# Statistics of the first normalisations taken for all tokens at the start, and the turn of y moved ahead of the recurrence's last sums

## The chip, the cores and the metric

One NeuronCore of a Trainium2 chip (trn2). The metric is the device time of one execution in microseconds (us); the median of several runs counts. PE is TensorE, DVE VectorE, ACT ScalarE, POOL GpSimd, SP the SyncE queue, which issues the DMAs here.

## What is computed

One layer of a small language model over 8 sequences of 2048 tokens with 64 features. The token encoder gives `h`; then (cut from the reference, with `_layernorm` twice on the way into the attention, once outside it and once as its own first step):

```python
h = _L0_tok_ref(x, ...)                                   # encoder: DFT features, matmul, norm, gelu, matmul
h = h + _L0_attn_ref(_layernorm(h, axis=-1), ...)         # fast-weight attention
h = h + _L0_ffn_ref(_layernorm(h, axis=-1), ...)          # 16 experts, 2 per token, and a norm

def _layernorm(x, axis=-1, eps=1e-05):
    m = jnp.mean(x, axis=axis, keepdims=True)
    v = jnp.var(x, axis=axis, keepdims=True)
    return (x - m) / jnp.sqrt(v + eps)

def _fast_rnn_forward(x, slow_W, out_W, ln_g, ln_b):
    o = layer_norm(x, ln_g, ln_b)                         # the second norm, of the normed x
    ...                                                   # q, k, v, rk, rv, beta, rbeta from o
    # per step of the scan, over the 8 sequences in turn:
    # q_rec = softmax(h); R = R + (bt * (vt - R kt)) kt^T; h = zt + R q_rec
    return x + out
```

The reshape in the attention makes the 8 sequences the steps of the scan (8 steps) and the 2048 tokens its batch.

## The kernel before, in words

The 2048 token positions are cut into 16 tiles of 128, one position to a partition; each tile holds the 8 sequences, so 8 steps of the recurrence run per tile. `h_all` holds all tiles in SBUF. The encoder fills `h_all` first, in pairs of tiles. Then each engine runs one hand-ordered instruction stream over the tiles, with semaphores between the streams. The first and last iterations are written out; the middle ones are a hardware loop of each engine (`Fori`, DVE L1004, PE L1324, ACT L1543).

A tile t takes part in several iterations: `front(t)` (L637) makes its two first norms, two iterations ahead; `elu`, the grams and the values are prepared one iteration ahead; iteration t runs the recurrence; the norm behind the attention (`back`, L875), the gates (L886) and the experts run in iteration t + 1; the last norm (`tail`, L941) in iteration t + 2.

DVE's iteration (L961) runs in this order: `tail(t - 2)` woven with `mix` and `dot`, `back(t - 1)` woven with `delta`, `rk_prep`, `gates(t - 1)` woven with `rk_sum`, two steps of `elu(t + 1)`, `init`, `r_dot`, `r_delta`, and then the recurrence. `weave` and the loop at L989 interleave generators: each step of the first half of the heads (`rec(t, 0)`) is followed by one of the second half and by one of `front(t + 2)`. A stage waits for its own last step (`settle`, L134) before it issues the next.

`front` (L637) takes mean and variance of a tile with `norm` (L517: two reductions and two wide steps of 512 elements per partition, and small ones), a reciprocal root by Newton steps (`rsqrt`, L542, 11 small steps), the second norm's scale from the first one's variance (again 11), and writes `onorm` and adds the normed value to `h_all`: 35 instructions. It runs for 14 tiles inside the recurrence loop, for the tiles 0 and 1 at the start, one after the other.

In a step i of the recurrence (L1227 on PE, L826 on DVE, L1511 on ACT): DVE multiplies (`zprod` L819, `prod` L858), PE sums the products over the earlier steps with identity matmuls into `h_ps` (L1223), DVE takes the maximum and subtracts it (`hmax` L867, `eh` L870), ACT takes the exponent (L1521) and copies hs (L1524). Beside this, PE runs one slot of the experts of tile t - 1 per step and prepares values and grams of tile t + 1. The grams go through DRAM (`move_grams`, SP, L430 and L436); the ACT copies of a gram unit wait until the unit before has been moved.

The experts' output of tile t - 1 stands in `y_ps` with features on the partitions. ACT copies it (`y_taken`, L1484), PE turns it (`y_turned`, L1292), and DVE's `tail` (L945) reads it. Both calls stand at the end of an iteration, behind the recurrence. The next iteration's first PE work is `h_turned` (L1183: the hs of all steps turned; L1195: the projection into `vec_ps`, for which `back` waits).

At the start, `elu(0)` (L659, four wide steps and a small one) follows `front(1)`; ACT's copies of the third and fourth key pair wait for its first and second step, and PE's grams for the fourth (`gram_of`, L1144).

Of the kernel before, what the change touches and what calls it, by code (L numbers as in the profile page):

```python
# [17 lines left out]
P = 128  # L18
ROWS, T = 8, 2048
NT = T // P  # L20
# [69 lines left out]
def ring_order(back, own, ahead):  # L90
# [7 lines left out]

STEPS = dict(setup=20 + RSQRT + ROWS + 8, encode=9 + RSQRT, front=NORM + 6 + RSQRT, mix=6, dots=2, elu=5, rkprep=2, rksum=4, rdots=15,
             back=NORM + 2, gates=19, init=2, delta=14, rdelta=13, rec0=74, rec1=74, tail=NORM + 5)


# [79 lines left out]
def build(nc, x, freq, tw1, tb1, tgam, tbet, tw2, tb2, slow, outw, lng, lnb, gw, gate_bias, fw1, fb1, fw2, fb2,  # L184
          fgam, fbet, dft_d, phase_d, ident_d, rank_d, out):
    ctx = ExitStack()
    with ctx:
        def sb(name, shape, dt=F32):
            return ctx.enter_context(nc.sbuf_tensor(name, shape, dt))
# [74 lines left out]
        xf = sb("xf", [P, ROWS, D])  # L264
        xT = sb("xT", [P, 512])
        lg = sb("lg", [P, 6, ROWS, E])
        gt = sb("gt", [P, 8, ROWS])
        g = sb("g", [P, E, GROUPS, GROWS])
        gT = sb("gT", [P, P])
# [99 lines left out]
        def of_tile(t):  # L369
            return h_all[:, bass.ds(t, 1)].rearrange("p a b d -> p (a b) d")  # L370
# [127 lines left out]
        def _(dve):  # L498
            V = nc.vector

            def stage(name, t):
                return Stage(dve, v_did[name], name, t)

            def over_d(y, n=D):
                return y.unsqueeze(2).broadcast_to([P, ROWS, n])

            def run(steps):
                for _ in steps:
                    pass
# [124 lines left out]
            dve.wait_ge(token_stored, NT)  # L634


            def front(t):  # L637
                a = stage("front", t)
                yield from norm(a, of_tile(t))
                a.did(V.tensor_tensor(sqr[:], cen[:], over_d(st[:, 3]), ALU.mult))  # L640

                a.did(V.tensor_tensor(st[:, 4], st[:, 2], st[:, 3], ALU.mult))
                yield
                a.settle()
                a.did(V.tensor_tensor(st[:, 4], st[:, 4], st[:, 3], ALU.mult))
                yield
                a.settle()
                a.did(V.tensor_scalar(st[:, 1], st[:, 4], EPS, None, ALU.add))
                yield
                a.settle()  # L650
                yield from rsqrt(a, st[:, 5], st[:, 1], st[:, 0])

                if not is_first(t):
                    dve.wait_ge(ring_full, fill(t - 2, "oT") + 1)
                a.did(V.tensor_tensor(onorm[:], sqr[:], over_d(st[:, 5]), ALU.mult))
                a.did(V.tensor_tensor(of_tile(t), of_tile(t), sqr[:], ALU.add))
                a.close()

# [337 lines left out]
                run(after)  # L996

            V.memset(kqT[:, :, :, 0, :], 1.0).then_inc(ones_set, 1)
            run(front(0))
            run(front(1))  # L1000
            run(elu(0))
            iteration(0)
            iteration(1)
            with dve.Fori(2, NT - 2) as t:  # L1004
# [10 lines left out]
        def _(pe):  # L1015
# [203 lines left out]
            def recurrence(t, last):  # L1219

                def summed(half, src, m, last):
                    for j in range(m):
                        mm = T_.matmul(h_ps[half][:, 0:HH * DH], ident[:], src[:, half * HH:(half + 1) * HH, j, :],  # L1223
                                       start=(j == 0 and not last), stop=(j == m - 1 and last), skip_group_check=True)
                    return mm

                for i in range(ROWS):  # L1227
                    for half in range(2):

                        pe.wait_ge(v_did[f"rec{half}"], t * STEPS[f"rec{half}"] + REC_Z(i))  # L1230
                        wait(pe, hs_copied[half], t * ROWS + i)
                        summed(half, zprod, i + 1, False).then_inc(z_summed[half], 1)
                    if not last:
                        for what, k in BESIDE[i]:
                            if what == "gram":
                                ahead(t + 1, what, k)
                    for half in range(2):
                        pe.wait_ge(v_did[f"rec{half}"], t * STEPS[f"rec{half}"] + REC_P2(i))
                        summed(half, prod, i + 1, True).then_inc(h_summed[half], 1)
                    if not is_first(t):  # L1240
                        experts(t - 1, *slots_beside(i))
                    if not last:
                        for what, k in BESIDE[i]:
                            if what != "gram":
                                ahead(t + 1, what, k)
# [49 lines left out]
            def iteration(t):  # L1295
                first, last = is_first(t), isinstance(t, int) and t == NT - 1
                if not first:
                    h_turned(t - 1)
                for i in range(ROWS // 2):
                    pair(t, "rk", i, RKC)  # L1300
                if not last:
                    o_turned(t + 1)
                    for p in range(2):
                        keys(t + 1, p)
                if not first:
                    gate_logits(t - 1)
                if not last:
                    for p in range(2, 4):
                        keys(t + 1, p)
                if not first:  # L1310
                    experts(t - 1, 0, FFN_BEFORE)
                recurrence(t, last)
                if not first:
                    y_turned(t - 1)

            pe.wait_ge(slow_sorted, SORTS)
            o_turned(0)
# [16 lines left out]
        def _(act):  # L1334
# [146 lines left out]
            def y_taken(t):  # L1481

                act.wait_ge(l2_done, t * E + E)
                S.copy(ysb[:], y_ps[:]).then_inc(y_copied, 1)  # L1484

            def iteration(t):
# [24 lines left out]
                for i in range(ROWS):  # L1511
                    if not last:
                        for what, k in BESIDE[i]:
                            if what == "gram":
                                ahead_taken(t + 1, what, k)
                    for half in range(2):
                        if i < ROWS - 1:

                            act.wait_ge(v_did[f"rec{half}"], t * STEPS[f"rec{half}"] + REC_EXP(i))
                            part = eh[:, half * HH:(half + 1) * HH]  # L1520
                            S.activation(part, part, ACT.Exp).then_inc(h_exp, 1)  # L1521
                        else:
                            act.wait_ge(h_summed[half], t * ROWS + ROWS)
                        S.copy(hs[:, i, half * HH:(half + 1) * HH],  # L1524
                               h_ps[half][:, 0:HH * DH].rearrange("p (h d) -> p h d", h=HH)).then_inc(hs_copied[half], 1)
                    if not first:
                        experts(t - 1, *slots_beside(i))
                    if not last:
                        for what, k in BESIDE[i]:
                            if what != "gram":  # L1530
                                ahead_taken(t + 1, what, k)
                if not first:
                    y_taken(t - 1)

            act.wait_ge(slow_sorted, SORTS)
            o_taken(0)
# [55 lines left out]
```

## Time and profile before

| | |
|---|---|
| median of 3 runs | 2781.18 us (2780.07 to 2790.58) |
| the profiled execution's own time | 2799.92 us |
| its span, first to last instruction | 2798.0 us |
| busy PE, DVE, ACT, POOL | 1962.4, 2305.6, 900.4, 377.7 us |
| mean granted clock of TensorE | 0.817 of full speed |

All durations come from the one profiled execution. A timeline row gives the start in us from the span's start, the duration, the engine, the line of the kernel, the operation with tiles and sizes and, in brackets, how long the engine idled before and what released it. A row with "x2" merges neighbouring instructions of one kind, and its duration runs to the end of the last.

### The profile page before, as it was taken

What the parts mean: (1) busy time and instruction counts of PE and PEld (TensorE: products, weight loads), DVE (VectorE), ACT (ScalarE), POOL (GpSimd) and SP (SyncE); (2) the same over time, 40 slices, a digit from 0 to 9 for tenths busy, and PEclk for the clock granted to TensorE, in tenths of its full rate; (3) what the DMA queues carried; (4) which work ended last, traced back from release to release, by engine and by line L of the source; (5) the groups of instructions that cost most, each with busy time, mean ns of one, the idle gap of its engine ahead of it and who ended that gap; (6) DMA issues with size and microseconds to landing.
All of it is one profiled execution on the core that took longest, in us unless ns stands there. A gap on an engine that the chain in (4) does not pass through costs nothing.

```text
span 2798.0 us, 42675 instructions
## 1 busy us (share of the span) xinstructions
PE 1962.4 (70%) x13746; PEld 1204.3 (43%) x13746; DVE 2305.6 (82%) x5152; ACT 900.4 (32%) x1920; POOL 377.7 (13%) x261
## 2 busy tenths in 40 slices
PE   1784376858685867768685858778686858686665
PEld 1452262626354443526263534536263534535251
DVE  0473889899898989888898989798888979798971
ACT  0343223333342323233333424232333324242212
POOL 0000002020120303020201102030202102030302
PEclk9895597979696988879697979688696969788787
DMA  3000002021111202020211111020201101020202
GB/s 74 0 0 8 8 16 61 16 54 28 32 39 28 51 16 64 19 61 21 54 28 32 40 35 44 15 64 19 61 21 47 35 25 44 14 65 17 65 1 69
DMA packets 101067, 97.36 MB, mean 35 GB/s; under 512 B 38878, under 2 KB 67839, under 8 KB 100609
## 3 DMA queue, kind: packets, MB, share of 16 engines
q1 hardware_dynamic: 100834, 94.33, 13.1%
q8 instruction: 137, 2.24, 0.3%
q14 instruction: 96, 0.79, 0.1%
HBM read 80.64 MB, written 13.63 MB: 34 GB/s over the span
## 4 chain that ended last, share of the span: by engine, by line
DVE 53%; PE 23%; issue 13%; ACT 6%; SPq 3%; DMA 1%; DVEq 0%; POOL 0%; ACTq 0%; POOLq 0%
PE h_ps L1223 6%; DVE prod L839 6%; DVE hs L755 6%; DVE zprod L819 5%; DVE rdots L759 5%; DVE qd L843 4%; DVE prod L858 4%; PE ring_ps L1096 3%; DVE hs L795 2%; SPq L383 2%; PE ring_ps L1128 2%; PE vec_ps L1195 2%; PE l_pair L1266 2%; PE y_ps L1280 1%; PE ring_ps L1183 1%
## 5 line engine op out<-in xcount | busy, mean ns | idle before, releaser
L487 POOL TENSOR_TENSOR gx<-xT,gb 128x512 f32<-128x512 f32 x256 | 377.0, 1475 | 2400.6 <-DMA gb<-g_rows 1798.2
L1223 PE MATMUL h_ps<-prod,ident 128*128 128x128 f32 x2304 | 323.5, 300 | 160.5 <-DVE prod L858 160.5
L1266 PE MATMUL l_pair<-gx,w 64*128 64x512 f32 x1024 | 325.9, 713 | 104.5 <-POOL gx L487 60.0
L1223 PEld LDWEIGHTS h_ps<-prod,ident 128*128 128x128 f32 x2304 | 300.5, 211 | 184.5 <-DVE prod L858 181.8
L1479 ACT ACTIVATE hT<-l_pair 128x1024 f32<-128x1024 f32 x256 | 263.3, 1028 | 301.7 <-PE l_pair L1266 301.6
L1223 PE MATMUL h_ps<-zprod,ident 128*128 128x128 f32 x2304 | 304.3, 288 | 29.6 <-DVE zprod L819 26.4
L1223 PEld LDWEIGHTS h_ps<-zprod,ident 128*128 128x128 f32 x2304 | 278.9, 199 | 85.2 <-issue 45.5
L1280 PE MATMUL y_ps<-hT,w 128*64 128x512 f32 x1024 | 290.8, 648 | 0.1
L839 DVE TENSOR_TENSOR prod<-rk,eh 128x384 f32<-128x384 f32 (+6 forms) x224 | 237.6, 1102 | 15.0 <-ACT eh L1521 13.4
L1096 PE MATMUL ring_ps<-slowT,oT 64*128 64x256 f32 (+1 forms) x768 | 203.6, 496 | 65.3 <-ACT v L1401 38.0
L1266 PEld LDWEIGHTS l_pair<-gx,w 64*128 64x128 f32 x1024 | 89.2, 204 | 267.8 <-issue 225.4
L843 DVE TENSOR_REDUCE qd<-prod 128x12 f32<-128x384 f32 (+6 forms) x224 | 201.9, 942 | 0.0
L819 DVE TENSOR_TENSOR zprod<-dots,u 128x128 f32<-128x128 f32 (+7 forms) x256 | 198.6, 815 | 2.9 <-PE h_ps L1223 1.3
L1521 ACT ACTIVATE eh<-eh 128x128 f32<-128x128 f32 x224 | 69.6, 311 | 400.8 <-DVE eh L870 399.2
L1128 PE MATMUL ring_ps<-oT,slowT 64*128 64x512 f32 x256 | 125.2, 1071 | 100.2 <-ACT kqT L1424 78.3
L1096 PEld LDWEIGHTS ring_ps<-slowT,oT 64*128 64x128 f32 x768 | 109.8, 223 | 183.1 <-issue 79.8
L858 DVE TENSOR_TENSOR prod<-ru,qd 128x128 f32<-128x128 f32 (+7 forms) x256 | 183.2, 757 | 0.0
L755 DVE TENSOR_TENSOR hs<-rk 128x1792 f32<-128x1792 f32 (+6 forms) x112 | 166.8, 1489 | 4.9
L1436 ACT COPY exT<-l_pair 128x512 f32<-128x512 f32 x128 | 68.7, 589 | 233.4 <-DMA gram_rows<-exT 151.3
L759 DVE TENSOR_REDUCE rdots<-hs 128x56 f32<-128x1792 f32 (+6 forms) x112 | 136.6, 1220 | 3.8
L1280 PEld LDWEIGHTS y_ps<-hT,w 128*64 128x64 f32 x1024 | 52.2, 139 | 201.6 <-issue 198.8
L945 DVE TENSOR_TENSOR cen<-y_ps,xf 128x512 f32<-128x512 f32 x16 | 11.1, 692 | 133.0 <-PE y_ps L1292 133.0
(194 smaller groups left out, 2946.6 us busy)
## 6 DMA issues: line engine op xcount, KB each, us to landing
gb<-g_rows SPq DMA_DIRECT2D x256, 256.0 KB, 3.9
gram_rows<-exT SPq DMA_DIRECT2D x512, 16.0 KB, 1.8
raw<-gram_rows SPq DMA_DIRECT2D x128, 64.0 KB, 2.3
out_h<-h_all SPq DMA_DIRECT2D x16, 256.0 KB, 2.8
kqT<-in_dft SPq DMA_DIRECT2D x1, 1536.0 KB
w<-in_L_ffn_w SPq DMA_DIRECT2D x3, 512.0 KB
g_rows<-gT SPq DMA_DIRECT2D x16, 64.0 KB, 1.5
prod<-in_phase SPq DMA_DIRECT2D x1, 873.0 KB
```

The costliest lines, as they stand in the source:

```text
L487: pool.tensor_tensor(gx[e % 2][:], xT[:], gb[slot][:, e % CHUNK, :], ALU.mult).then_inc(gx_ready, 1)
L755: a.did(V.tensor_tensor(rprod[:, :, 0:m, :], rk[:, :, i + 2:, :], rk[:, :, i + 1:i + 2, :].broadcast_to([P, H, m, DH]), ALU.mult))
L759: a.did(V.tensor_reduce(rdots[:, :, i, i + 1:], rprod[:, :, 0:m, :], AX, ALU.add))
L819: a.did(V.tensor_tensor(zprod[:, hh, 0:m, :], dots[:, hh, 0:m, ROWS + i].unsqueeze(3).broadcast_to([P, HH, m, DH]), u[:, hh, 0:m, :], ALU. ...
L839: a.did(V.tensor_tensor(p_[:, :, 0:m + 1, :], rk[:, hh, 0:m + 1, :], eh_.unsqueeze(2).broadcast_to([P, HH, m + 1, DH]), ALU.mult))
L843: a.did(V.tensor_reduce(qd_[:, :, 0:m + 1], p_[:, :, 0:m + 1, :], AX, ALU.add))
L858: a.did(V.tensor_tensor(p_[:, :, 0:m, :], ru[:, hh, 0:m, :], qd_[:, :, 1:m + 1].unsqueeze(3).broadcast_to([P, HH, m, DH]), ALU.mult))
L1096: return T_.matmul(ps[:, at:at + n], oT[half:half + D, r // 2, :], slowT[half:half + D, c0:c0 + n], start=True, stop=True)
L1223: mm = T_.matmul(h_ps[half][:, 0:HH * DH], ident[:], src[:, half * HH:(half + 1) * HH, j, :], start=(j == 0 and not last), stop=(j == m - ...
L1266: mm = T_.matmul(l1_ps[a], w1[rows, e, :], gx[e % 2][rows, :], start=True, stop=True)
L1280: mm = T_.matmul(y_ps[a * D:(a + 1) * D, :], w2[:, e, :], hT[e % 2][:, a, :], start=(e == 0), stop=(e == E - 1), skip_group_check=True)
L1479: S.activation(hT[e % 2][:], l1_pair[:], ACT.Relu).then_inc(hT_ready, 1)
```

## The change

`token_stats` is new: it takes mean and variance of several tiles at once (four at a time: two reductions and two wide steps of up to 2048 elements per partition, and one small step), then both reciprocal roots for all of these tiles in steps of up to 112 elements. It runs once for the tiles 0 and 1, ahead of `front(0)`, and once for the other 14, woven into `elu(0)` with four of its steps behind each step of `elu`; what is left of it runs after `elu(0)`. `front` then keeps four wide steps: subtract the mean, times the first scale, times the second scale, and the addition to `h_all`. Temporaries lie in `zprod` and `lg`, which are free then.

On PE and ACT `y_turned(t - 1)` and `y_taken(t - 1)` move from behind the recurrence into its last step (i = 7): on PE between the sums of the z products and the sums of the last products, on ACT ahead of the last hs copies.

```diff
+STAT_TILES = 4
+FIRST_STATS = 2
+def stat_steps(tiles):
+    return 5 * -(-tiles // STAT_TILES) + 5 + 2 * RSQRT
...
-... front=NORM + 6 + RSQRT, ...
+... front=4, stats0=stat_steps(FIRST_STATS), stats1=stat_steps(NT - FIRST_STATS), ...
...
+            def token_stats(name, lo, hi):
+                a = stage(name, 0)
+                for at in range(lo, hi, STAT_TILES):
+                    n = min(STAT_TILES, hi - at) * ROWS
+                    src = h_all[:, at:at + n // ROWS].rearrange("p t b d -> p (t b) d")
+                    some = slice(at * ROWS, at * ROWS + n)
+                    centred = zprod[:]...
+                    a.did(V.tensor_reduce(mean_all[:, some], src, AX, ALU.add))
+                    yield
+                    a.settle()
+                    a.did(V.tensor_scalar(mean_all[:, some], mean_all[:, some], 1.0 / D, None, ALU.mult))
...
+                    a.did(V.tensor_tensor(centred, src, mean_all[:, some].unsqueeze(2).broadcast_to([P, n, D]), ALU.subtract))
...
+                    a.did(V.tensor_tensor(centred, centred, centred, ALU.mult))
...
+                    a.did(V.tensor_reduce(var_all[:, some], centred, AX, ALU.add))
...
+                a.did(V.tensor_scalar(var, var, 1.0 / D, None, ALU.mult))
...
+                a.did(V.tensor_scalar(x, var, EPS, None, ALU.add))
...
+                yield from rsqrt(a, one, x, t)
+                a.did(V.tensor_tensor(var, var, one, ALU.mult))
...
+                a.did(V.tensor_tensor(var, var, one, ALU.mult))
...
+                a.did(V.tensor_scalar(x, var, EPS, None, ALU.add))
...
+                yield from rsqrt(a, two, x, t)
+                a.close()
             def front(t):
                 a = stage("front", t)
-                yield from norm(a, of_tile(t))
-                a.did(V.tensor_tensor(sqr[:], cen[:], over_d(st[:, 3]), ALU.mult))
-                a.did(V.tensor_tensor(st[:, 4], st[:, 2], st[:, 3], ALU.mult))
...
-                yield from rsqrt(a, st[:, 5], st[:, 1], st[:, 0])
+                def of(y):
+                    return over_d(y[:, bass.ds(t * ROWS, ROWS)])
+                a.did(V.tensor_tensor(cen[:], of_tile(t), of(mean_all), ALU.subtract))
+                yield
+                a.settle()
+                a.did(V.tensor_tensor(sqr[:], cen[:], of(scale_all[:, 0]), ALU.mult))
+                yield
+                a.settle()
                 if not is_first(t):
                     dve.wait_ge(ring_full, fill(t - 2, "oT") + 1)
-                a.did(V.tensor_tensor(onorm[:], sqr[:], over_d(st[:, 5]), ALU.mult))
+                a.did(V.tensor_tensor(onorm[:], sqr[:], of(scale_all[:, 1]), ALU.mult))
+                yield
                 a.did(V.tensor_tensor(of_tile(t), of_tile(t), sqr[:], ALU.add))
                 a.close()
...
+            run(token_stats("stats0", 0, FIRST_STATS))
             run(front(0))
             run(front(1))
-            run(elu(0))
+            stats = token_stats("stats1", FIRST_STATS, NT)
+            weave(elu(0), stats, 4)
+            run(stats)
             iteration(0)
...
# PE, recurrence, step i:
+                    if i == ROWS - 1 and not is_first(t):
+                        y_turned(t - 1)
                     for half in range(2):
                         pe.wait_ge(v_did[f"rec{half}"], t * STEPS[f"rec{half}"] + REC_P2(i))
                         summed(half, prod, i + 1, True).then_inc(h_summed[half], 1)
...
                 recurrence(t, last)
-                if not first:
-                    y_turned(t - 1)
...
# ACT, step i:
+                    if i == ROWS - 1 and not first:
+                        y_taken(t - 1)
                     for half in range(2):
...
-                if not first:
-                    y_taken(t - 1)
```

## Rows read from the trace of the kernel before

**Rows 1.** The page, busy time of each engine, with share and instructions.
```profile
PE 1962.4 (70%) x13746; PEld 1204.3 (43%) x13746; DVE 2305.6 (82%) x5152; ACT 900.4 (32%) x1920; POOL 377.7 (13%) x261
```

**Rows 2.** Waits of the whole span: waiter, releaser, us in total, times, longest.
```profile
DVE cen L945 <- PE y_ps L1292: 133.0, 16, 52.5
...
DVE hb L879 <- PE vec_ps L1195: 13.0, 8, 7.2
```

**Rows 3.** Timeline of DVE at ends of tiles (columns as told above).
```profile
556.44 0.69 DVE L945 TENSOR_TENSOR cen<-y_ps,xf 128x512 f32<-128x512 f32 x1 [5.92 <-PE y_ps L1292]
...
1621.16 2.35 DVE L858 TENSOR_TENSOR prod<-ru,qd 128x1024 f32<-128x1024 f32 x2
1627.81 0.69 DVE L945 TENSOR_TENSOR cen<-y_ps,xf 128x512 f32<-128x512 f32 x1 [4.30 <-PE y_ps L1292]
...
1780.61 0.69 DVE L945 TENSOR_TENSOR cen<-y_ps,xf 128x512 f32<-128x512 f32 x1 [7.03 <-PE y_ps L1292]
...
2560.11 0.69 DVE L945 TENSOR_TENSOR cen<-y_ps,xf 128x512 f32<-128x512 f32 x1 [4.39 <-PE y_ps L1292]
```

**Rows 4.** Timeline of PE at the end of the tile of 1547.
```profile
1615.52 3.84 PE L1223 MATMUL h_ps<-zprod,ident 128*128 128x128 f32 x32
1622.43 3.84 PE L1223 MATMUL h_ps<-prod,ident 128*128 128x128 f32 x32 [3.07 <-DVE prod L858]
1627.11 0.66 PE L1292 MATMUL y_ps<-ident,gx 128*128 128x128 f32 x4 [0.84 <-ACT gx L1484]
...
1631.10 3.43 PE L1183 MATMUL ring_ps<-ident,hs 128*128 128x128 f32 x16 [3.33 <-issue]
```

**Rows 5.** Queue instructions of three lines there: ns min/median/max, first and last start.
```profile
L1238 PEldq ALU_OP  x2: 32/32/32, 1606.4 to 1617.2; - x2
...
L1004 DVEq COMPARE_BRANCH  x1: 56/56/56, 1623.8 to 1623.8; - x1
L1004 DVEq FUSED_REGOPS  x1: 51/51/51, 1626.5 to 1626.5; - x1
...
L1324 PEldq COMPARE_BRANCH  x1: 3486/3486/3486, 1627.2 to 1627.2; - x1
```

**Rows 6.** Timeline of ACT there.
```profile
1615.61 1.07 ACT L1442 COPY rv<-ring_ps 128x512 f32<-128x512 f32 x2 [0.71 <-PE ring_ps L1096]
```

**Rows 7.** Timeline of all engines at the start.
```profile
206.98 0.63 DVE L519 TENSOR_REDUCE st<-h_all 128x8 f32<-128x512 f32 x1
...
216.69 0.68 DVE L656 TENSOR_TENSOR h_all<-h_all,sqr 128x512 f32<-128x512 f32 x1
...
223.18 0.62 ACT L1424 ACTIVATE kqT<-ring_ps 128x512 f32<-128x512 f32 x1
...
227.89 2.36 DVE L666 SCALAR_TENSOR_TENSOR kqT<-exT,kqT 128x1024 f32<-128x1024 f32 x2
...
244.15 0.48 PE L1159 MATMUL l_pair<-kqT 32*64 32x128 f32 x2 [0.77 <-ACT rv L1442]
...
297.65 2.29 DVE L726 TENSOR_TENSOR rk<-rk,rkm 128x2048 f32<-128x2048 f32 x1
```

**Rows 8.** Timeline of DVE in two recurrences, with front (1547) and without (2483).
```profile
1547.91 1.57 DVE L819 TENSOR_TENSOR zprod<-dots,u 128x128 f32<-128x128 f32 x2
...
1556.70 0.47 DVE L870 TENSOR_TENSOR eh<-h_ps,hmax 128x128 f32<-128x128 f32 x2
...
2483.08 1.61 DVE L819 TENSOR_TENSOR zprod<-dots,u 128x128 f32<-128x128 f32 x2
...
2488.88 0.47 DVE L870 TENSOR_TENSOR eh<-h_ps,hmax 128x128 f32<-128x128 f32 x2
...
2553.36 2.35 DVE L858 TENSOR_TENSOR prod<-ru,qd 128x1024 f32<-128x1024 f32 x2
```

**Rows 9.** Busy time by stretch: window, length, engines (instructions), granted clock, DMA share, GB/s.
```profile
1478.10:1627.81 149.71, 109.50 (x825) 66.40 (x825) 138.83 (x309) 52.90 (x114) 24.05 (x16) 0.86 0.15 39
...
1939.00:2095.65 156.65, 117.16 (x825) 71.45 (x825) 138.75 (x308) 52.90 (x114) 23.73 (x16) 0.80 0.14 37
```

## Prediction: the working, made before the changed kernel was seen

> **What bounds the kernel now.** I read the busy shares first. DVE is busy 82% of the span, PE 70%, ACT 32% [rows 1], so the order of DVE's work sets the length, and a PE or ACT saving counts only where DVE waits for it. Then the list of waits: DVE waits 133.0 us for the turned y, sixteen times [rows 2]; the last of these, 52.5 us, is the end of the kernel, where everything is serial. That leaves 80.5 us at fifteen ends of tiles. Then the timeline there. The recurrence's last products end at 1621.16 + 2.35 = 1623.51, and DVE starts the tail at 1627.81, 4.30 us later [rows 3]. In this gap PE sums the products, ACT copies hs and then y, PE turns y [rows 4]. The gap is 4.30 at five of the eleven returns of DVE's loop and 5.8 to 7.0 at the other six (7.03 at 1780.61), where PE ran at the low clock. Next I looked at what comes last after that: `back` (L879) waits for PE's `vec_ps` at eight tiles of sixteen, 13.0 us in all [rows 2], and elsewhere only for the tail. So PE is close behind, and a tail that starts earlier meets `vec_full` next. Last the queues' own rows: both engines pay for the jump back. On PE the branch itself lasts 3.49 us; on DVE the branch is at 1623.8 and the body's first register step at 1626.5 [rows 5]. DVE's jump is hidden inside the y wait today.
>
> **y ahead of the last sums.** Removed from the path: the ACT copy (0.6), its hand-over (0.84) and the turn (0.66) [rows 4], 1.5 us seen from PE (end of sums 1626.27 to end of turn 1627.77). The same four transposes and one copy run earlier, and I cost them at nothing. Cover on ACT: its last job before is the copy of rv, done at 1616.68 [rows 6], so y is copied by about 1617.3. Cover on PE: the z sums end at 1615.52 + 3.84 = 1619.36, the turn takes 0.66, and the last product sums start at 1622.43 only because DVE's product arrives then [rows 4]: 2.4 us to spare. Were this cover gone, each tile would pay up to the 0.6 + 0.66. Behind the new wait on PE stand these last sums, for which ACT's hs copy and the next tile wait; behind ACT's new wait the same hs copy.
>
> Where the stall goes: DVE's jump comes out of its cover. From the last product's end at 1623.51 to 1626.5 are 3.0 us [rows 3, 5]; with the register steps I take 3.15. The tail so starts 4.30 - 3.15 = 1.15 earlier at five returns and 5.9 - 3.15 = 2.75 earlier at six. Does `vec_full` follow? PE's sequencer runs ahead of its matmuls: it computes the wait for the last sums at 1617.2, 2.2 us before the z sums end [rows 4, 5]. Its branch, which today is at 1627.2 behind the y wait, can then go at about 1626.27 - 2.2 = 1624.1, and `h_turned` comes 3 us earlier; if it only moves with the sums' end, 1.5 us. I take 3: rows show the running ahead. Then DVE's 2.75 is paid in full, and the sum is 5 x 1.15 + 6 x 2.75 = 22 us (with 1.5: 5 x 1.15 + 6 x 1.5 = 15).
>
> The Trainium skill ("Runtime: NRT & Kernel Launch", Instruction fetch mechanics) speaks against this part: a taken branch to a place outside the two pages held stalls for a fetch. This trace has the stall, 2.7 us on DVE from branch to first step [rows 5]. Without such a stall the eleven tails would gain 3 us each (PE's limit), 33 us in place of 22; I go by the rows.
>
> Four tails have no return of DVE's loop before them. The first gains its whole 5.92 [rows 3]: neither engine jumps there, so PE is far ahead of `back`. The tail of 2409 still has PE's return, 3. The two last have 4.39 and more [rows 3]; PE has no jump there, 4.4 each. Sum 17.7, and the part gives 22 + 18 = 40 us (33 to 45).
>
> **Front without its statistics.** `front` shrinks from 35 instructions to 4 in 14 tiles. But these steps lie between the recurrence's, and what they cost must be read there. The kernel has its own experiment: iterations 14 and 15 have no front. In the tile of 1547 the first exponent's input is done 1556.70 + 0.47 - 1547.91 = 9.26 us after the first z product; without front 2488.88 + 0.47 - 2483.08 = 6.27 [rows 8]. The whole recurrence takes 1623.51 - 1547.91 = 75.60 with it [rows 3, 8] and 2553.36 + 2.35 - 2483.08 = 72.63 without [rows 8]. So all of front costs 3.0 us, all of it before the first exponent; the 29 later steps are free, since PE's sums, or ACT behind the gram transfers, come last there. Now the new front puts its four 512-wide steps in exactly that stretch, where today four wide and two narrow ones stand. A wide step is 0.68 long [rows 7] and blocks the next for some 0.6: 2.4 of the 3.0 stay. I take 0.5 us per tile, 14 x 0.5 = 7 us. Bounds: nothing, if the freed slots fall into waits or under POOL's multiplications; 3.0 x 14 = 42, were the four steps free, which I hold for far off, as wide steps in that stretch do cost. `front`'s wait for the turn of `oT` moves from its 34th step to its third; PE turns `oT` in the first part of the iteration, some 50 us before, so I cost it at nothing.
>
> **Statistics at the start.** Today front(0) runs from 206.98 to 216.69 + 0.68 = 217.37 [rows 7]: 7 wide steps of 0.7 and 28 narrow ones of 0.2. New: `stats0` has 4 steps of 1024 elements (half of 2.29 [rows 7] and a little, 1.25), and 28 narrow ones, 10.6 us; front(0) then four wide, 2.8. It ends at 220.4: PE's `o_turned`, the keys and ACT's copies come 3.0 later, and the first key pair is copied at 223.18 + 0.62 + 3.0 = 226.8 in place of 223.8; front(1) is short and hidden. Then `elu(0)`: between its four steps of 1.2 (two take 2.36 [rows 7]) the weave puts three lots of four statistics steps, each three of 2048 elements (2.29 [rows 7]) and a narrow one, 7.1. The fourth elu step ends at 226.8 + 4 x 1.2 + 3 x 7.1 = 252.9. PE's first gram needs it and begins at 244.15 today, when it is ready for it [rows 7]: +8.8. The grams, SP's row transfers and DVE's first mix are a chain behind it, so the whole later kernel moves by 9 us. The other 21 us of the statistics lie in DVE's wait for these transfers. Bounds: 3, if the grams were not held by elu (they are, by PE's wait for 4 steps); 12, with 10% on each wide step.
>
> **Sum.** +9 - 40 - 7 = -38 us on the profiled execution's own 2799.92 (span 2798.0). The median of the runs is 2781.18, 19 us less; a tile at the low clock takes 157, at the high one 150 [rows 9], so some 2.7 tiles more run high there, and such a tile gains 1.6 less: 4 us. So 2781.18 - 34 = 2747.
>
> **Rivals.**
> - Moved, not removed: PE's branch waits for the sums and front gives nothing. y: 15 + 5.9 + 1.5 + 8.8 = 31; both sorts of tile then gain nearly alike, so the 4 us fall away: 9 - 31 = -22, 2759. For it: `back` already waits for PE at half of the tiles [rows 2]. Against: the sequencer's head start [rows 5].
> - DVE's return gets cheap. The body has 309 engine instructions a tile [rows 9] plus register steps; it loses 31 and their waits. If it then fits what is held, the 11 us above are gained as well: 2736. The Trainium skill's rule on two pages (same section) would give this where the body lies within them. Against: no row shows where the body lies, and PE's return is as dear as DVE's [rows 5].
> - Clock. PE's granted clock averages 0.86 in a tile of 149.7 and 0.80 in one of 156.7 [rows 9], 7 us. The edit fills PE's idle ahead of the last sums and shortens it after: four tiles more at the high level give 2719, three more at the low level 2768.
> - Slower: the y wait in front of the last sums holds them. Its place is PE's queue; it decides from a turn later than 2.4 us beyond today's estimate, costs each tile the excess, and from 2.4 + 34/15 = 4.7 us late the gain is gone; at 6 us late on 15 tiles the time is 2801. Against: the rv copy ends 5.7 us before the sums start [rows 4, 6].
> - The change doesn't do what it says: the statistics are only moved to the start, where they cost 9; that is the first rival's half.
>
> **How the numbers follow.** Forecast 2747, chance 0.45; moved 0.2; cheap return 0.08; clock up 0.12, clock down 0.12; slower 0.03. A measurement of this kernel can tell about 0.5% (14 us) from no change. Faster by more: all of the forecast, the cheap return and the clock up, three quarters of "moved" and half of "clock down", 0.85, less something for what I did not see: 0.82. Same 0.14, slower 0.04. The range reaches from the clock-up case to beyond "moved" and "clock down": 2716 to 2771.
>
> **What would show it.** In the changed kernel DVE's idle before the tail should be near 3.1 us at the loop's returns, with the branch still 2.7 us ahead of the first step, and near zero at the first tail; `vec_full` should end few waits of `back`; PE's branch should lie before the end of the last sums; the first exponent's input should come 8.5 to 9 us after the first z product; the first gram should start near 253. It would be wrong if the y turn ended the wait of the last sums, if the tiles' clock changed, or if the grams at the start were held by something else.

## The result, and the profile after

The changed kernel takes **2709.75 us** (median; 2696.79 to 2718.66), the kernel before 2785.88 beside it: a ratio of 0.972, 95% interval [0.967, 0.977], 76 us less. Forecast were 34 us less and a range from 2716 to 2771; the time lies 6 us below its lower end. The profiled execution has a span of 2706.4, 91.6 less than before.

Summed from the timeline of DVE, tile by tile:

| us | before | after | difference | predicted |
|---|---|---|---|---|
| first z product | 332.1 | 339.7 | +7.6 | +9 |
| idle ahead of the 15 tails in the loop and behind it | 80.5 | 35.6 | -44.9 | -40 |
| idle ahead of the last tail, at the kernel's end | 52.5 | 51.0 | -1.4 | 0 |
| from a tail to the next first z product, 14 tiles | 1011.0 | 978.6 | -32.4 | 0 |
| recurrences, 16 | 1214.7 | 1192.7 | -22.0 | -7 |

The other 1.5 us are the last tile's `back` (26.1, now 27.7). The profiled execution of before took 2799.92 us, 14 us more than the median, so these differences add up to more than the 76 us. So the start and the idle before the tails came nearly as worked out; what is missing stands in the two last rows.

The page, busy time of each engine: DVE has lost 417 instructions and 14 us of work, and its share has risen from 82% to 85% [rows 1].

```profile
PE 1887.0 (70%) x13746; PEld 1151.9 (43%) x13746; DVE 2291.5 (85%) x4735; ACT 899.5 (33%) x1920; POOL 393.8 (15%) x261
```

The list of waits of the changed kernel (waiter, releaser, us in total, times, longest):

```profile
DVE cen L998 <- PE y_ps L1350: 51.0, 1, 51.0
...
DVE cen L998 <- issue: 35.1, 12, 3.3
...
DVE lg L944 <- PE vec_ps L1268: 25.3, 7, 6.1
...
PE ring_ps L1239 <- issue: 17.6, 9, 2.1
...
DVE hb L932 <- PE vec_ps L1251: 10.0, 3, 7.1
```

and two rows of the same list of the kernel before, which the prediction did not use:

```profile
DVE lg L891 <- PE vec_ps L1212: 59.6, 13, 6.1
...
PE ring_ps L1183 <- issue: 39.7, 12, 3.6
```

The y wait is gone but for the end of the kernel, against 133.0 us in sixteen [rows 2]; in its place stand pauses with nothing to wait for ("issue"): eleven of some 3.2 us, which are DVE's return, and 0.27 us at the first tail. `back` waits less, 10.0 against 13.0 [rows 2]. But a third wait has shrunk as well: DVE's wait for the **gate logits** (L891, now L944), from 59.6 us to 25.3. And PE's own idle ahead of `h_turned`, the first work behind its return, is 2.0 us in the mean where it was 3.3 (17.6 / 9 and 39.7 / 12); at three more returns ACT's hs copy ends a shorter one, and over all twelve it is 1.6 us.

The timeline of DVE in the changed kernel: the first tail, and the end of the tile of 1066:

```profile
554.16 0.69 DVE L998 TENSOR_TENSOR cen<-y_ps,xf 128x512 f32<-128x512 f32 x1 [0.27 <-issue]
...
1139.09 2.35 DVE L911 TENSOR_TENSOR prod<-ru,qd 128x1024 f32<-128x1024 f32 x2
...
1144.56 0.69 DVE L998 TENSOR_TENSOR cen<-y_ps,xf 128x512 f32<-128x512 f32 x1 [3.11 <-issue]
...
1157.05 0.69 DVE L932 TENSOR_TENSOR hb<-h_all,vec_ps 128x512 f32<-128x512 f32 x1 [0.24 <-DVE h_all L1011]
...
1170.56 0.29 DVE L944 COPY lg<-vec_ps 128x128 f32<-128x128 f32 x1
```

PE there:

```profile
1137.12 0.60 PE L1350 MATMUL y_ps<-ident,gx 128*128 128x128 f32 x4
1140.36 3.84 PE L1279 MATMUL h_ps<-prod,ident 128*128 128x128 f32 x32 [2.64 <-DVE prod L911]
1146.11 1.09 PE L1239 MATMUL ring_ps<-ident,hs 128*128 128x128 f32 x8 [1.91 <-issue]
...
1149.35 3.78 PE L1251 MATMUL vec_ps<-outT,ru 128*128 128x64 f32 x32 [0.77 <-ACT ru L1514]
```

The turn of y ends at 1137.72, 2.64 us before the last sums start, and these still wait for DVE's product, as in [rows 4]. `h_turned` begins 1.9 us behind the sums' end; in rows 4 it is 4.8. The queues' rows of the two loop lines show why:

```profile
L1060 DVEq COMPARE_BRANCH  x1: 63/63/63, 1141.7 to 1141.7; - x1
L1060 DVEq FUSED_REGOPS  x1: 51/51/51, 1144.5 to 1144.5; - x1
...
L1380 PEldq COMPARE_BRANCH  x1: 3592/3592/3592, 1142.1 to 1142.1; - x1
```

PE's branch is as long as before (3.49 in rows 5) but starts at 1142.1, 2.1 us before the sums end at 1144.20. DVE's takes 2.8 us from the branch to the body's first step, now in the open. The Trainium skill ("Runtime: NRT & Kernel Launch", Instruction fetch mechanics) has a taken branch out of the two pages held stall for a fetch; both rows agree as far as the stall goes, and that it is a fetch no run here shows.

Last, the granted clock. Windows of the two kernels (length, busy us of PE, PEld, DVE, ACT and POOL with instructions, granted clock, DMA share, GB/s): first the sums and the turn of y, then PE's idle at the return, then `h_turned` with `vec_ps`. Before, at the tail of 1163.94:

```profile
1158.50:1163.91 5.41, 4.49 (x36) 4.07 (x36) 1.14 (x2) 1.02 (x3) 0.00 (x0) 1.00 0.01 3
1163.91:1167.49 3.58, 0.00 (x0) 0.00 (x1) 3.52 (x9) 0.00 (x0) 0.00 (x0) 0.97 0.02 5
1167.49:1176.83 9.34, 8.57 (x50) 7.87 (x50) 7.99 (x23) 2.34 (x4) 0.00 (x0) 0.68 0.01 2
```

After, at the tail of 1144.56:

```profile
1137.12:1144.20 7.08, 4.44 (x38) 4.01 (x36) 4.32 (x11) 0.27 (x1) 0.00 (x0) 1.00 0.01 3
1144.20:1146.11 1.91, 0.00 (x0) 0.01 (x1) 1.52 (x4) 0.27 (x1) 0.00 (x0) 1.00 0.02 4
1146.11:1153.13 7.02, 6.01 (x50) 5.41 (x50) 6.68 (x21) 2.15 (x4) 0.00 (x0) 1.00 0.01 2
```

Behind the 3.58 us of idle PE's clock falls to the 1.2 GHz level for a part of the fifty matmuls (0.68 in the mean), and they take 9.34 us; behind 1.91 us it stays at 2.4 GHz and they take 7.02. The Trainium skill ("TensorE: Matmul & The Clock Gate", the section on HAM oscillation) has PE's clock fall when PE idles too long between bursts of work; these rows agree, and the change shortens just such an idle, but e7 and e10 below show the clock fall behind a short idle too. DVE takes the gate logits 32.0 us behind the tail in the tile before (1195.95), after a wait of 5.63, and 26.0 us in the one after (1170.56), without a wait.

A short fall does no such harm: the 12 us behind the tail of 1013.52 have a mean clock of 0.86, and the logits come after 26.0 us. What tells the tiles apart is the clock further on, from 12 to 16.5 us behind the tail's start. The two windows below show it in the kernel before, behind the tail of 1013.52 and behind that of 1163.94 (logits after 32.0 us):

```profile
1025.52:1030.02 4.50, 2.60 (x16) 1.79 (x16) 4.00 (x12) 2.92 (x5) 0.00 (x0) 1.00 0.01 2
1175.94:1180.44 4.50, 3.84 (x16) 2.84 (x17) 3.45 (x10) 1.08 (x2) 0.00 (x0) 0.50 0.01 2
```

From the second to the thirteenth tail this clock is either 1.00 or at most 0.58, in these two kernels and in all experiments below. Where it is 1.00 the logits come 25.4 to 28.1 us behind the tail (two tiles of e5 apart), elsewhere after 28.7 us or more; the second kind is called late here. Before, nine of the twelve tiles are late and take 73.8 us from the tail to the next first z product, the three others 70.0; after, four are late (72.4) and eight not (69.4). Five fewer late tiles at 3.8 us are some 19 of the 32.4 us, an estimate from these means. What makes a tile late is not shown: PE's idle at the return is 3.1 to 3.6 us for both kinds before, and 0.4 to 2.1 us for both after.

### The profile page after: what moved, and what is told of

It reads as the page before. It is cut to its first block and busy times, and to the rows that moved or that the text cites. A ratio compares the mean times of both kernels' runs of the same rounds, so it can differ in the third digit from the quotient of the medians.

```text
span 2706.4 us, 41936 instructions
## 1 busy us (share of the span) xinstructions
PE 1887.0 (70%) x13746; PEld 1151.9 (43%) x13746; DVE 2291.5 (85%) x4735; ACT 899.5 (33%) x1920; POOL 393.8 (15%) x261
## 5 line engine op out<-in xcount | busy, mean ns | idle before, releaser
L499 POOL TENSOR_TENSOR gx<-xT,gb 128x512 f32<-128x512 f32 x256 | 393.1, 1538 | 2292.9 <-DMA gb<-g_rows 1720.0
L1279 PE MATMUL h_ps<-prod,ident 128*128 128x128 f32 x2304 | 310.7, 293 | 165.4 <-DVE prod L911 165.3
L1279 PEld LDWEIGHTS h_ps<-prod,ident 128*128 128x128 f32 x2304 | 286.4, 203 | 192.2 <-DVE prod L911 189.7
L1279 PE MATMUL h_ps<-zprod,ident 128*128 128x128 f32 x2304 | 292.2, 281 | 27.7 <-DVE zprod L872 26.4
L1279 PEld LDWEIGHTS h_ps<-zprod,ident 128*128 128x128 f32 x2304 | 268.1, 192 | 78.7 <-issue 41.6
L892 DVE TENSOR_TENSOR prod<-rk,eh 128x384 f32<-128x384 f32 (+6 forms) x224 | 253.7, 1174 | 35.7 <-ACT eh L1579 35.7
L1152 PE MATMUL ring_ps<-slowT,oT 64*128 64x256 f32 (+1 forms) x768 | 188.9, 462 | 48.7 <-ACT v L1457 21.3
L1184 PE MATMUL ring_ps<-oT,slowT 64*128 64x512 f32 x256 | 117.2, 1005 | 100.0 <-ACT kqT L1480 78.3
L808 DVE TENSOR_TENSOR hs<-rk 128x1792 f32<-128x1792 f32 (+6 forms) x112 | 159.6, 1425 | 4.9
L1273 PE MATMUL ring_ps<-ident,g 128*128 128x128 f32 x16 | 7.5, 472 | 159.9 <-DVE g L989 159.9
```

What stands on the lines that cost most here:

```text
L499: pool.tensor_tensor(gx[e % 2][:], xT[:], gb[slot][:, e % CHUNK, :], ALU.mult).then_inc(gx_ready, 1)
L808: a.did(V.tensor_tensor(rprod[:, :, 0:m, :], rk[:, :, i + 2:, :], rk[:, :, i + 1:i + 2, :].broadcast_to([P, H, m, DH]), ALU.mult))
L892: a.did(V.tensor_tensor(p_[:, :, 0:m + 1, :], rk[:, hh, 0:m + 1, :], eh_.unsqueeze(2).broadcast_to([P, HH, m + 1, DH]), ALU.mult))
L1152: return T_.matmul(ps[:, at:at + n], oT[half:half + D, r // 2, :], slowT[half:half + D, c0:c0 + n], start=True, stop=True)
```

## The experiments

**Theory A**: the earlier y lets PE branch ahead of the sums' end, PE's idle at its return gets shorter, the granted clock behind it stays up, and DVE waits less for the gate logits. **Theory B**: only what the prediction worked out happens (DVE's earlier tail, `vec_full` 3 us earlier), and the shorter front carries the rest. Ratios below are to the kernel before on the same chip. In the table "idle" is PE's idle ahead of `h_turned` (mean of the rows "issue"), "clock" the granted clock in the 12 us behind the tail's start (mean of the twelve tails from the second to the thirteenth), "logits" the time from the tail's start to the copy of the gate logits (mean of 14 tiles), "late" the number of late tiles among those twelve, each from the kernel's own profiled execution.

| kernel | idle | clock | logits | late | ratio, 95% interval |
|---|---|---|---|---|---|
| before | 3.3 | 0.78 | 29.8 | 9 | |
| changed | 2.0 | 0.91 | 27.3 | 4 | 0.972 [0.967, 0.977] |
| e1 y part alone | 2.0 | 0.96 | 26.5 | 2 | 0.971 [0.967, 0.975] |
| e2 statistics alone | 3.5 | 0.68 | 30.4 | 8 | 1.001 [0.999, 1.003] |
| e3 before, 16 idle transposes at the return | 1.9 | 0.92 | 27.5 | 3 | 0.988 [0.985, 0.992] |
| e4 changed, elu first | 2.0 | 0.96 | 26.4 | 1 | 0.968 [0.963, 0.973] |
| e5 changed, PE's end late | 3.4 | 0.81 | 31.6 | 7 | 0.990 [0.986, 0.994] |
| e6 before, 16 idle transposes elsewhere | 3.3 | 0.73 | 30.6 | 10 | 1.006 [1.003, 1.009] |
| e7 e4 with 8 idle transposes | 1.8 | 0.87 | 29.1 | 7 | 0.973 [0.967, 0.978] |
| e8 e2 with e3's transposes | 1.9 | 0.98 | 26.5 | 1 | 0.988 [0.982, 0.994] |
| e9 as e3, 8 | 2.6 | 0.78 | 29.5 | 6 | 1.003 [0.998, 1.007] |
| e10 as e3, 32 | 2.0 | 0.80 | 34.1 | 12 | 1.019 [1.009, 1.028] |

**e1 and e2, one part each.** e1 is the kernel before with `y_turned` and `y_taken` moved ahead of the last sums; e2 is the changed kernel with both put back:

```diff
-                    if i == ROWS - 1 and not is_first(t):
-                        y_turned(t - 1)
...
                 recurrence(t, last)
+                if not first:
+                    y_turned(t - 1)
```

> Only the turn of y is moved ahead of the last sums; the statistics stay in front. Theory A (TensorE's pause at its loop's return decides the clock of the stretch behind it): the whole surprise belongs to this half, so the time falls by some 72 us, to about 2714, DVE waits at the tails for 3.1 us at the returns, its wait for the gate logits falls from 59.6 us to about 25, and the first 12 us behind a tail's start show a granted clock near 0.9 in place of 0.78. Theory B (my prediction's own terms, the rest from the shorter front): only the 40 us forecast for this part, about 2746.

> Only the statistics are moved; y is copied and turned behind the recurrence as before. The start is some 8 us later and the recurrences of 14 tiles are 0.7 us shorter. Theory A: 8 - 10 = -2 us, no difference that can be told, about 2784, with the granted clock and the wait for the gate logits as before. Theory B: the shorter front carries the rest of the gain, some 40 us: about 2745.

Measured: 2713.54 and 2794.5. The whole gain is the y part's; the statistics' part makes no difference that shows. In e2 the recurrences are 18 us shorter all the same (1196.5 in place of 1214.7); the idle ahead of the tails is 6 us longer (86.7), the first z product 4 us later, and the clock behind the tail lower.

**e3, the clock without the change.** Sixteen transposes of the identity into a bank that is free, behind the turn of y, so that PE works while its sequencer branches:

```diff
                 if not first:
                     y_turned(t - 1)
+                    pe.wait_ge(hs_copied[0], t * ROWS + ROWS)
+                    for _ in range(16):
+                        T_.transpose(h_ps[0][:, 0:P], ident[:], ident[:])
```

> The kernel before, with 16 transposes of the identity into a bank that is free then, issued by TensorE behind the turn of y in each iteration. They run while its branch is under way, in an idle stretch of 3.3 us, and nobody waits for them. Theory A: the clock of the stretch behind the return rises from 0.78 toward 0.9, the wait for the gate logits falls, and the time falls by 25 to 35 us, to about 2755. Theory B, and any theory in which the order or the earlier start matters: no gain, 2786 or a little more.

Measured: 2758.22. DVE's y wait is not shorter (140.3 us), `h_turned` no earlier, and still 34 us are gained on that chip (before: 2792.6). Windows of the tail of 1008.85 (turn and transposes with the sums; idle; `h_turned` and `vec_ps`):

```profile
1001.85:1010.56 8.71, 7.87 (x52) 7.44 (x52) 2.75 (x5) 1.02 (x3) 0.00 (x0) 0.80 0.02 4
1010.56:1012.32 1.76, 0.00 (x0) 0.01 (x1) 1.76 (x6) 0.00 (x0) 0.00 (x0) 1.00 0.00 0
1012.32:1019.34 7.02, 6.01 (x50) 5.41 (x50) 6.51 (x22) 2.15 (x4) 0.00 (x0) 1.00 0.02 5
```

The idle is 1.76 us, and the fifty matmuls take the 7.02 us that they take in the changed kernel.

**e4, elu ahead of the statistics.**

```diff
-            weave(elu(0), stats, 4)
+            run(elu(0))
```

> The changed kernel, but the statistics of the other 14 tiles run behind elu(0) in place of between its steps. They then take about 42 us from some 241 to 283, and the first transfers are awaited until 290, so they are hidden whole. The first gram starts at 246.8 (in place of 252.3), all later work is 5.5 us earlier: about 2704. If the statistics were held up there or held up others, the first mix would start later than 290.

Measured: 2704.48. PE's wait of 6.43 us for `elu` ahead of the first gram, which the changed kernel has, is gone, and the first z product comes at 334.95 in place of 339.66: so much of the later start is the weave's. In time e4 can't be told from the changed kernel.

**e5, PE late again, y still early.** The changed kernel with an idle copy and turn at the end of PE's iteration, where y's own stood:

```diff
                 recurrence(t, last)
+                if not first:
+                    pe.wait_ge(y_again, t)
+                    pe.wait_ge(hs_copied[0], t * ROWS + ROWS)
+                    for q in range(GROWS):
+                        T_.transpose(h_ps[0][:, q * P:(q + 1) * P], ysb[:, q * P:(q + 1) * P], ident[:])
...
+                if not first:
+                    S.copy(ysb[:], vec_ps[:]).then_inc(y_again, 1)
```

> The changed kernel, but PE ends each iteration as it did before: behind the last sums ACT makes one more 128x512 copy (of vec_ps, into ysb) and PE waits for it and turns it into a bank that nobody reads, and only then goes to its loop's branch. y itself stays turned early, so DVE's tail starts as early as in the changed kernel. Theory A (PE's pause sets the granted clock behind it, and with it the wait for the gate logits): h_turned starts some 4.8 us after the sums' end as before, the clock in the first 12 us behind the tail's start falls from 0.91 back toward 0.78, the copy of the gate logits falls back from 26 to 31 us behind the tail in most tiles, and the time rises by about 5 us at eight tiles, to about 2750 (2735 to 2765). Theory B (the gain is DVE's own earlier tail and the shorter front): PE's lateness of 2.9 us is covered by the 3.7 us between vec_full and its user, so the time stays at 2710 to 2722.

Measured: 2762.58, in A's range and far from B's. DVE's tails start as early as in the changed kernel (3.25 us in the row below), but the idle is 3.42 us, the clock behind it 0.68, and the logits come 34.5 us behind the tail. Windows and DVE's rows at the tail of 1454.70:

```profile
1450.37:1457.37 7.00, 6.08 (x36) 5.66 (x36) 3.72 (x7) 1.02 (x3) 0.00 (x0) 0.76 0.01 2
1457.37:1460.79 3.42, 0.01 (x2) 0.01 (x1) 3.42 (x10) 0.00 (x0) 0.00 (x0) 0.97 0.02 5
1460.79:1470.12 9.33, 8.56 (x50) 7.85 (x50) 5.44 (x18) 2.34 (x4) 0.00 (x0) 0.68 0.01 2
```

```profile
1454.70 0.69 DVE L999 TENSOR_TENSOR cen<-y_ps,xf 128x512 f32<-128x512 f32 x1 [3.25 <-issue]
...
1489.24 0.29 DVE L945 COPY lg<-vec_ps 128x128 f32<-128x128 f32 x1 [5.60 <-PE vec_ps L1269]
```

Lateness has a part in it, and e5 can't tell it from the clock: `back` waits 46.3 us here (10.0 in the changed kernel), the gate logits 59.2 (25.3), and e7 below has as many late tiles and takes 46 us less on the same chip, of which the earlier start of e4 explains some 5. But in three tiles of this run (tails 707.88, 855.23, 1763.33) the logits come at 27.0 to 27.4 although `h_turned` is late. The clock in the 12 us behind these tails is 0.86, as it is at 1454.70; the difference comes behind that, here at 707.88 and at 1454.70:

```profile
719.88:724.38 4.50, 3.65 (x26) 2.66 (x24) 4.01 (x12) 2.12 (x4) 0.00 (x0) 1.00 0.00 0
1466.70:1471.20 4.50, 4.50 (x26) 4.22 (x27) 1.16 (x4) 0.00 (x0) 0.00 (x0) 0.58 0.00 0
```

**e6, the same transposes in another place**: ahead of each recurrence, in the kernel before.

```diff
+                    for _ in range(16):
+                        T_.transpose(h_ps[0][:, 0:P], ident[:], ident[:])
                 recurrence(t, last)
```

> The kernel before with the same sixteen idle transposes as in e3_fill, but ahead of each iteration's recurrence in place of behind its y turn. They are added work that nobody waits for. Theory A: the pause at PE's return is as before, so the clock of 0.78 behind the tail stays, and with it the wait for the gate logits of some 60 us in all: 2785 to 2795, the kernel before within its measurement. A rival for e3_fill's gain (any added instructions move the loop body's place or keep the clock up wherever they stand) expects e3_fill's 2758 here too.

Measured: 2807.64 beside 2798.78, a little slower. So it's not the added work as such that gains in e3, but its place in the idle at the return.

**e7, a filler on top of the change**: e4 with eight transposes behind the last sums, without a wait.

```diff
                 recurrence(t, last)
+                if not first and not last:
+                    for _ in range(8):
+                        T_.transpose(vec_ps[:, 0:P], ident[:], ident[:])
```

> The changed kernel with elu(0) ahead of the statistics (as in e4_elu_first) and eight idle transposes behind the last sums of each iteration, into a bank that is free there, without a wait. Theory A: one or two tiles of twelve still fall to the low clock in e4_elu_first; the filler keeps them up, which is worth 4 to 5 us each; it makes h_turned 1.1 us later, inside the 3.7 us to its user. Expected 2700 (2692 to 2708). If the filler only delays PE: 2704 to 2720.

Measured: 2716.4 beside 2798.78; no better than the change. The idle is as short, yet the clock behind the tail fell below 0.7 in the second 6 us of six tiles of twelve. Against e4, on which it is built, the stretches from tail to first z product are 30 us longer (996.7, there 966.3), though the two intervals overlap. A's expectation missed here.

**e8, statistics with e3's filler**: e2 with e3's diff.

> The statistics part alone, with the filler of e3_fill. In e2_stats_only the recurrences were 1.5 us shorter and the time was unchanged, as the clock behind the tail was lower (0.66 to 0.70 in the first 12 us). Theory A: the filler lifts the clock, the 1 us a tile of the statistics comes out: 2758 of e3_fill less 12 to 18 and 4 to 8 more at the start, about 2750 (2742 to 2756). Rival (the statistics are worth nothing in the loop): 2762 to 2766, e3_fill and the later start.

Measured: 2756.2 beside 2798.78, the ratio of e3; the interval takes in both expectations. With the clock up in eleven tiles of twelve the tile takes 150 us, as in e3's good tiles: the recurrences are 1.5 us shorter, and in most tiles the first z product comes 2 us later behind the tail (70.0 against 68.0). The tiles of the kernel before that are not late have 70.0 as well. No wait is longer; most of the 2 us is in three of DVE's own steps (`hs`, L808), which take 1.68, 1.00 and 1.27 us behind the tail of 1009.81, where those of e3 behind 1008.85 take 0.96, 0.69 and 0.67. What lengthens them stays open. On the clock e8 is the cleanest run. `h_turned` comes 5.1 us behind the sums' end in the mean, no earlier than before, and in eleven of the twelve tiles DVE hardly waits for the logits:

```profile
1159.78 0.69 DVE L998 TENSOR_TENSOR cen<-y_ps,xf 128x512 f32<-128x512 f32 x1 [5.90 <-PE y_ps L1348]
...
1185.76 0.29 DVE L944 COPY lg<-vec_ps 128x128 f32<-128x128 f32 x1
```

**e9 and e10, the amount**: e3 with 8 and with 32 transposes.

> As e3_fill, with eight idle transposes in place of sixteen behind the y turn of the kernel before. In the profile of e3_fill PE's idle ahead of h_turned at the return is 1.76 us (3.3 before) and the clock in the first 6 us behind the tail's start 0.94 (0.77 before). Theory A (the length of the pause decides): eight cover about 1 us of the 3.3, the pause is near 2.4 us, the clock lies between, and so does the time: about 2775 (2765 to 2788). If it's the mere presence of work behind the turn: 2758 as e3_fill.

> As e3_fill, with thirty-two idle transposes. The pause at the return should be no shorter than in e3_fill (about 1.8 us), as PE's sequencer must hand out the transposes before it branches; h_turned comes some 2 us later. Theory A: the clock stays as high as in e3_fill, the wait for the gate logits stays short, but vec_full comes 1.3 to 2 us past the end of the tail, so that the gain shrinks by 15 to 20 us: about 2775. A theory by which more filler is always better expects 2750 or less; one by which PE's lateness alone counts, whatever the clock, expects 2815 (before plus 11 tiles of 2 us).

Measured: 2803.44 and 2854.93 beside 2804.94. Eight leave an idle of 2.6 us, and nothing is gained; e9's profiled execution, which has the six late tiles, took 2790.31 us and is among its fastest. Thirty-two leave one as short as in e3, and the kernel is slower than before. A's 2775 missed both times. In e10 `h_turned` comes 7.0 us behind the sums' end (5.2 in e3) and `back` waits 59.8 us (11.7), so lateness has a part here too. Windows of e10 at the tail of 1516.23:

```profile
1509.27:1519.69 10.42, 9.57 (x68) 9.15 (x68) 4.50 (x10) 1.02 (x3) 0.00 (x0) 0.84 0.01 3
1519.69:1521.42 1.73, 0.00 (x0) 0.00 (x1) 1.73 (x5) 0.00 (x0) 0.00 (x0) 1.00 0.00 0
1521.42:1532.50 11.08, 10.07 (x50) 9.32 (x50) 6.35 (x21) 2.25 (x4) 0.00 (x0) 0.57 0.01 3
```

The idle is 1.73 us and the clock falls behind it all the same, to 0.57. So A holds in its last half in every run (where the clock is still down 12 us behind the tail, the logits are late), but a short idle alone doesn't keep the clock up. What else decides where it falls stays open. Time and clock go together without any edit: of the executions of the kernel before on the chip of e5, one took 2763.0 us at a mean granted clock of 0.835 and one 2801.51 us at 0.813.

## Why the prediction was wrong, step by step

- **y ahead of the last sums, DVE's side: right.** At the eleven returns the idle ahead of the tail fell from 57.9 to 34.8 us, 23.1 (forecast 22); it is 3.1 to 3.3 us there, as worked out, and 0.27 at the first tail. The cover on PE and ACT held: the turn ended 2.64 us before the sums could start. At the end of the loop a term was small: the tail behind 2184 has no stall left (0.36) and gained 5.6 in place of 3, and the two last gained 10.6 in place of 8.8.
- **PE's branch ahead of the sums' end: right**, 2.1 us ahead, and `h_turned` 3.2 us earlier in the mean (4.8, now 1.6 behind the sums' end).
- **The step that failed** is what these 3 us do. The sum used them only to let `vec_full` follow ("Then DVE's 2.75 is paid in full, and the sum is 5 x 1.15 + 6 x 2.75 = 22 us"), and left the stretch behind `back` as it was. The trace of before has the wait for the gate logits, 59.6 us in thirteen, in that stretch, and the idle of 3.3 us ahead of low-clock matmuls; neither stood in the sum. From tail to first z product the tiles lost 32.4 us; in e1, the y part alone, 44.0 (1011.0 to 967.0). e5 keeps DVE's earlier tail and the shorter front and gives up these 3 us: 0.990, or 28 us of 2785.9. That this is near the forecast's 34 is chance, as `back` waits 46.3 us there. The prediction's last line names the sign that came: it would be wrong "if the tiles' clock changed".
- **The rival on the clock named the right thing**, at a chance of 0.12: four tiles more at the high level were to give 2719. In the changed kernel eight of twelve tiles take the logits by 26 to 28 us behind the tail, before three; five tiles more, at its 7 us each, give 2712. That this is 2 us from the measured time is partly luck, as the shorter recurrences stood in it with 7 us only. The tiles between the first and the thirteenth tail went from 154.4 to 147.9 us in the mean. The two levels lay in one trace, and I priced how many tiles change level without asking what makes a tile change it.
- **Front: the size was off.** In most tiles the first exponent's input comes 8.50 us after the first z product, at the edge of the 8.5 to 9 forecast. But "the 29 later steps are free" failed. DVE's rows around the fourth exponent's input, before (tile of 1547):

```profile
1579.96 1.55 DVE L819 TENSOR_TENSOR zprod<-dots,u 128x640 f32<-128x640 f32 x2
...
1581.91 0.68 DVE L655 TENSOR_TENSOR onorm<-sqr,st 128x512 f32<-128x512 f32 x1
1582.51 0.68 DVE L656 TENSOR_TENSOR h_all<-h_all,sqr 128x512 f32 x1
1583.31 0.49 DVE L870 TENSOR_TENSOR eh<-h_ps,hmax 128x128 f32<-128x128 f32 x2
```

and after (tile of 1066):

```profile
1097.16 1.55 DVE L872 TENSOR_TENSOR zprod<-dots,u 128x640 f32<-128x640 f32 x2
1098.63 0.48 DVE L920 TENSOR_REDUCE hmax<-h_ps 128x4 f32<-128x128 f32 x2
1099.03 0.48 DVE L923 TENSOR_TENSOR eh<-h_ps,hmax 128x128 f32<-128x128 f32 x2
```

  Two wide steps of front stood right ahead of the fourth exponent (1583.31 + 0.49 - 1547.91 = 35.9 us after the first z product; now 1099.03 + 0.48 - 1066.57 = 32.9). Two of those 3 us are given back before the fifth: DVE waits 1.53 us for ACT's exponential (0.18 before), and the product behind it takes 2.90 us in place of 2.02. The 14 recurrences with a front lost 1.55 us each, not 0.5, and the term of 7 us measured 22. The tile of 1547 (75.60), from which the forecast read the cost of front, is also of the cheaper kind: seven recurrences before take 77.2 to 77.7 us, at a granted clock of 0.95 where the tile of 1547 has 0.98; in the changed kernel none takes over 76.2, and these seven tiles have 0.98 to 1.00. So a part of the 1.55 goes with the clock as well. That this part is worth nothing all the same (e2; the changed kernel beside e1) comes from its cost at the start and from the stretches behind the tail, 978.6 us against 967.0 in e1, where more tiles kept the clock. The forecast's net of +2 for it was near by two misses that cancel.
- **The start: right.** The first gram is at 252.42 (forecast 253), the first z product 7.6 us later (forecast 9). One trace gives the start to some 5 us only: in the kernels that leave it untouched (before, e1, e3, e6, e9, e10) the first z product comes at 327.0 to 332.6, with the weave (changed, e2, e5, e8) at 336.2 to 340.9.
- **The slower rival** didn't come: nothing waits behind the new waits.

## What to carry to other kernels

When an edit moves an engine's last wait in a loop, look at the idle that this engine has at its return and at the granted clock of the stretch behind it: a late wait there can cost nearly as much again in the work behind it as in the wait itself (here 32 us beside 45). If the trace holds tiles at two levels, find what stands ahead of the slow ones before pricing anything by their number, and read the clock in short stretches: a mean of 0.86 over 12 us stood for both kinds here. And a step is free where it stands only if the rows beside it show the wait that covers it; the list of a kernel's waits is to be read down to the ones that the diff doesn't touch.

## What the runs showed that I had not expected

Sixteen idle transposes behind the y turn make the kernel before 1.2% faster; eight do nothing, thirty-two make it 1.9% slower, and sixteen ahead of the recurrence 0.6% slower. In e10 the granted clock was 1.00 in the first 6 us behind the tail's start in all of the twelve tiles, and 0.55 to 0.58 in the 6 us after that in eleven of them. In the changed kernel PE's branch takes 3.59 us and PE's idle is 1.91: the sums that are queued ahead of a branch cover the rest of it.
